# Folding products of 64 terms to 32: accumulating transfers in place of half of GpSimd's adds, and a new spread of gathers

## The diff under test

Of the pooled units, 25 before, six are left, all in the last tile. In each of the tiles 1, 2 and 3, fourteen units (220 pairs a tile, 480 pairs being in all the units of a tile beside their own pairs) are folded from 64 products to 32 by seven transfers that GpSimd issues, one for two units. A transfer reads the second halves of both units' products and adds them to the first halves in place; VectorE's multiply writes these units with the halves apart, so that each half is one run of up to 2 KB a partition. VectorE then reduces 32 products a pair, five units after the second of the two. The eleven product buffers become one tensor, which VectorE sets to zero at the start. The gathers of the tiles 2 and 3 are spread anew: three or four ahead of each transfer in the tiles 1 and 2. The transposes of a tile's third and fourth groups of rows move from its units 1 and 7 to its units 7 and 14. The sets of units that ScalarE sums are worked out from the last tile backwards, with the same weights.

```diff
-POOL_UNITS = ((), (33, 35, 37), (9, 14, 17, 21, 25, 29, 33), (5, 7, 9, 11, 14, 17, 20, 21, 23, 25, 27, 29, 31, 33, 35))
+POOL_UNITS = ((), (), (), (3, 5, 7, 12, 25, 33))
 POOL_LEVELS = (32, 16, 8)
+MOST_FOLDS = ((9, 11), (14, 15), (17, 20), (21, 23), (24, 27), (28, 31), (32, 35))
+FOLD_PAIRS = ((), MOST_FOLDS, MOST_FOLDS, MOST_FOLDS)
+HALF = UNIT_PAIRS * DIM // 2
 POOL_LAG = 5
-EARLY_GATHERS, GATHERS_EACH = (32, 32, 14, 0), (0, 0, 3, 0)
+EARLY_GATHERS, GATHERS_EACH = (32, 0, 11, 4), (0, 3, 4, 0)
+FOLDS = [(tile * UNITS + a, tile * UNITS + b) for tile in range(TILES) for a, b in FOLD_PAIRS[tile]]
+def fold_of(g):
+    return next((k for k, units in enumerate(FOLDS) if g in units), None)
...
 def share_sums():
-    sets = [set(range(UNITS))]
-    for tile in range(TILES):
+    sets = [set()]
+    for tile in reversed(range(TILES)):
...
-            if pooled(tile * UNITS + u):
-                dve += STEP_WEIGHT + pairs * POOL_LEVELS[-1] / DIM
-            elif u in sets[-1] and not ends and act + ACT_WEIGHT * pairs <= dve + STEP_WEIGHT + pairs:
+            if pooled(g) or fold_of(g) is not None:
+                dve += STEP_WEIGHT + pairs * (POOL_LEVELS[-1] / DIM if pooled(g) else 0.5)
+            elif u in sets[0] or not ends and act + ACT_WEIGHT * pairs <= dve + STEP_WEIGHT + pairs:
                 chosen.add(u)
                 act += ACT_WEIGHT * pairs
...
 def sums_behind(g):
-    after_last = range(g - POOL_LAG + 1, g) if g == TOTAL - 1 else []
-    own = [g - 1] if g > 0 and not pooled(g - 1) else []
-    found = own + [v for v in (g - POOL_LAG, *after_last) if pooled(v)] + [g] * (g == TOTAL - 1)
+    last = g == TOTAL - 1
+    due = range(g - POOL_LAG, g + 1 if last else g - POOL_LAG + 1)
+    own = [g - 1] if g > 0 and not pooled(g - 1) and fold_of(g - 1) is None else []
+    late = [v for v in due if pooled(v)]
+    late += [v for units in FOLDS if units[1] in due for v in units]
+    found = own + late + [g] * (last and g not in own and g not in late)
     return [v for v in found if not by_act(v)]
...
-ROWS_AT = {1: 2, 7: 3, 28: 0, 34: 1}
+ROWS_AT = {7: 2, 14: 3, 28: 0, 34: 1}
...
-        product = [sb(f"product{g}", [ROWS, UNIT_PAIRS * DIM]) for g in range(PRODUCT_BUFFERS)]
+        product = sb("product", [ROWS, PRODUCT_BUFFERS, UNIT_PAIRS * DIM])
...
+        def split_view(g):
+            n = UNITS_OF[g % UNITS][2]
+            halves = product[:, g % PRODUCT_BUFFERS, :].rearrange("p (c x) -> p c x", c=2)
+            return halves[:, :, 0:n * DIM].rearrange("p c (h i e) -> p h i c e", h=2, e=DIM // 2)
...
+            def fold(k):
+                a, b = sorted(g % PRODUCT_BUFFERS for g in FOLDS[k])
+                pool.wait_ge(product_ready, FOLDS[k][1] + 1)
+                width = max(UNITS_OF[g % UNITS][2] for g in FOLDS[k]) * DIM
+                pool.dma_start(product[:, a:b + 1:b - a, 0:width], product[:, a:b + 1:b - a, HALF:HALF + width],
+                               accum_op=ALU.add).then_inc(folded[k % 2], 16)
...
-                for u in POOL_UNITS[tile]:
-                    add_products(tile * UNITS + u)
-                    gather(begun, begun + GATHERS_EACH[tile])
-                    begun += GATHERS_EACH[tile]
+                for u in range(UNITS):
+                    g = tile * UNITS + u
+                    k = fold_of(g)
+                    if pooled(g):
+                        add_products(g)
+                    elif k is not None and g == FOLDS[k][1]:
+                        gather(begun, begun + GATHERS_EACH[tile])
+                        begun += GATHERS_EACH[tile]
+                        fold(k)
...
+            dve.memset(product[:, :, :], 0.0).then_inc(products_zeroed, 1)
+            dve.wait_ge(products_zeroed, 1)
...
+                k = fold_of(g)
+                if k is not None:
+                    dve.wait_ge(folded[k % 2], 16 * (k // 2 + 1))
+                    terms = split_view(g)[:, :, :, 0, :]
...
+                else:
+                    halves = factor.rearrange("p (i c e) -> p i c e", c=2, e=DIM // 2)
+                    done = dve.tensor_tensor(
+                        split_view(g), t_ps[g % T_BUFFERS][:, :, 0:width].rearrange(
+                            "p h (i c e) -> p h i c e", c=2, e=DIM // 2),
+                        halves.unsqueeze(1).to_broadcast([ROWS, 2, n, 2, DIM // 2]), ALU.mult)
```

More of the change, by code:

```diff
@@ L59, in first_unit @@
     return next(u for u, unit in enumerate(UNITS_OF) if unit[0] == m)
-POOL_UNITS = ((), (33, 35, 37), (9, 14, 17, 21, 25, 29, 33), (5, 7, 9, 11, 14, 17, 20, 21, 23, 25, 27, 29, 31, 33, 35))
+POOL_UNITS = ((), (), (), (3, 5, 7, 12, 25, 33))
 POOL_LEVELS = (32, 16, 8)
+MOST_FOLDS = ((9, 11), (14, 15), (17, 20), (21, 23), (24, 27), (28, 31), (32, 35))
+FOLD_PAIRS = ((), MOST_FOLDS, MOST_FOLDS, MOST_FOLDS)
+HALF = UNIT_PAIRS * DIM // 2
 POOL_LAG = 5
-EARLY_GATHERS, GATHERS_EACH = (32, 32, 14, 0), (0, 0, 3, 0)
-assert sum(a + b * len(c) for a, b, c in zip(EARLY_GATHERS, GATHERS_EACH, POOL_UNITS)) >= (TILES - 1) * FIELDS
+EARLY_GATHERS, GATHERS_EACH = (32, 0, 11, 4), (0, 3, 4, 0)
+assert sum(a + b * len(c) for a, b, c in zip(EARLY_GATHERS, GATHERS_EACH, FOLD_PAIRS)) >= (TILES - 1) * FIELDS
+FOLDS = [(tile * UNITS + a, tile * UNITS + b) for tile in range(TILES) for a, b in FOLD_PAIRS[tile]]
+assert all(not UNITS_OF[u][3] for pairs in FOLD_PAIRS for pair_of in pairs for u in pair_of)
 assert all(not UNITS_OF[u][3] for units in POOL_UNITS for u in units)
+def fold_of(g):
+    return next((k for k, units in enumerate(FOLDS) if g in units), None)
 def pooled(g):
@@ L100, in share_sums @@
                 dve += STEP_WEIGHT + pairs
-        sets.append(chosen)
-    return sets[1:]
+        sets.insert(0, chosen)
+    return sets[:-1]
 ACT_UNITS = share_sums()
@@ L324, in build @@
         product_ready = sem("product_ready")
+        products_zeroed = sem("products_zeroed")
         pool_added = sem("pool_added")
+        folded = [sem(f"folded{c}") for c in range(2)]
         act_summed = sem("act_summed")
@@ L350, in product_view @@
             width = n + extra
-            return product[g % PRODUCT_BUFFERS][:, 0:2 * width * DIM].rearrange("p (h i e) -> p h i e", h=2, e=DIM)
+            return product[:, g % PRODUCT_BUFFERS, 0:2 * width * DIM].rearrange("p (h i e) -> p h i e", h=2, e=DIM)
+        def split_view(g):
+            n = UNITS_OF[g % UNITS][2]
+            halves = product[:, g % PRODUCT_BUFFERS, :].rearrange("p (c x) -> p c x", c=2)
+            return halves[:, :, 0:n * DIM].rearrange("p c (h i e) -> p h i c e", h=2, e=DIM // 2)
         def own_pair(g):
@@ L356, in own_pair @@
             at = 2 * (n + 1) * DIM
-            return product[g % PRODUCT_BUFFERS][:, at:at + DIM]
+            return product[:, g % PRODUCT_BUFFERS, at:at + DIM]
         block = ctx.enter_context(nc.Block())
@@ L583, in _ @@
                 factor = emb[tile % 2][:, i0 * DIM:i0 * DIM + width]
[L584 to L587, removed]
+                if fold_of(g) is None:
+                    done = dve.tensor_tensor(
+                        product[:, g % PRODUCT_BUFFERS, 0:2 * width].rearrange("p (h x) -> p h x", h=2),
+                        t_ps[g % T_BUFFERS][:, :, 0:width],
+                        factor.unsqueeze(1).to_broadcast([ROWS, 2, width]), ALU.mult)
+                else:
+                    halves = factor.rearrange("p (i c e) -> p i c e", c=2, e=DIM // 2)
+                    done = dve.tensor_tensor(
+                        split_view(g), t_ps[g % T_BUFFERS][:, :, 0:width].rearrange(
+                            "p h (i c e) -> p h i c e", c=2, e=DIM // 2),
+                        halves.unsqueeze(1).to_broadcast([ROWS, 2, n, 2, DIM // 2]), ALU.mult)
                 if u == 0:
```

## The computation

```python
e = jnp.stack([tbl_0[ids[:, 0]], tbl_1[ids[:, 1]], ..., tbl_31[ids[:, 31]]], axis=1)   # [512, 32, 64]
rows, cols = np.triu_indices(32, k=1)                                                  # 496 pairs
p, q = e[:, rows, :], e[:, cols, :]
pij = jnp.einsum('bpe,dpe,bpd->bp', p, kernel, q)       # kernel [64, 496, 64]
z = pij @ W.T + b                                       # W [256, 496]
h = jnp.concatenate([z, dense_ctx], axis=1)             # dense_ctx [512, 16]
h = jnp.maximum(h @ W_top1 + b_top1, 0.0)               # 512
h = jnp.maximum(h @ W_top2 + b_top2, 0.0)               # 256
y = h @ W_top3                                          # [512, 1]
```

## Baseline

| what | value |
|---|---|
| time, median of 3 runs | 258.02 us (257.75 to 258.44) |
| profiled execution: its time, its span | 258.13 us, 256.3 us |
| busy: VectorE, TensorE, ScalarE, GpSimd | 210.8, 200.3, 197.3, 178.4 us |
| VectorE multiplies L584, 156 | 154.3 us busy |
| VectorE sums L571, 88 | 67.1 us busy |
| ScalarE sums L625, 776 pairs | 166.9 us busy |
| GpSimd adds L406, 75 (25 units of three) | 56.7 us busy |
| GpSimd gathers L394, 128 | 121.0 us busy, 38.9 us idle before them |
| VectorE's wait before its first multiply (L500 releases it) | 16.1 us |
| VectorE's waits for TensorE's products (L496) | 13.6 us in 17 waits, the longest 3.5 us |

### Profiler output for the unedited kernel

The page is one execution under the profiler, slowest core; times in us unless marked ns, Lnnn a source line. Parts: engine busy times, 40 slices in busy tenths (PEclk is TensorE's granted clock), DMA queues, the critical chain, the costliest instruction groups (busy, mean ns, idle before and its releaser), DMA issues.

```text
span 256.3 us, 4799 instructions
## 1 busy us (share of the span) xinstructions
PE 200.3 (78%) x952; PEld 100.0 (39%) x952; DVE 210.8 (82%) x252; ACT 197.3 (77%) x1746; POOL 178.4 (70%) x209
## 2 busy tenths in 40 slices
PE   0147596767865999988786999978758999999686
PEld 0024242222232455543333455433224545443465
DVE  0025979999999699999998978789999986999921
ACT  2007599999999869999989997987819688599511
POOL 5777777777777777777397788888850785699600
PEclk9999979999999799999999999979997999999858
DMA  4456789722211111111001110000000000000000
GB/s 102 128 169 210 254 289 354 197 44 45 44 44 36 29 28 27 26 28 27 10 3 26 27 23 15 17 18 17 15 15 0 3 4 0 1 3 1 0 0 3
DMA packets 9551, 14.61 MB, mean 57 GB/s; under 512 B 4129, under 2 KB 5265, under 8 KB 9522
## 3 DMA queue, kind: packets, MB, share of 16 engines
q1 hardware_dynamic: 5426, 10.10, 12.4%
q0 software_dynamic: 4096, 4.20, 8.1%
HBM read 14.28 MB, written 0.00 MB: 56 GB/s over the span
## 4 chain that ended last, share of the span: by engine, by line
POOL 42%; PE 30%; issue 16%; DVE 9%; DMA 2%; ACT 0%; DVEq 0%
POOL emb L394 34%; PE t_ps L496 18%; POOL product L406 8%; DVE product L584 5%; DVE pij L571 3%; PE job_ps L450 2%; PE job_ps L457 2%; PE job_ps L467 2%; PE t_ps L538 1%; PE job_ps L461 1%; DMA emb<-tbl,ids_sb 1%; DMA ids_sb<-ids 1%; PE job_ps L436 1%; PE act_ps L547 0%; PE job_ps L431 0%
## 5 line engine op out<-in xcount | busy, mean ns | idle before, releaser
L584 DVE TENSOR_TENSOR product<-t_ps,emb 128x1024 f32<-128x1024 f32 (+4 forms) x156 | 154.3, 1021 | 29.8 <-PE t_ps L500 16.1
L625 ACT ACTIVATE product<-product 128x64 f32<-128x64 f32 x776 | 166.9, 438 | 13.0 <-DVE product L584 13.0
L496 PE MATMUL t_ps<-k_sb,emb_t 64*128 64x512 f32 (+5 forms) x624 | 146.5, 573 | 23.8 <-DVE product L584 16.3
L625 ACT ACTIVATION_READ_ACCUMULATOR product<-product 128x1 f32 x776 | 159.6, 352 | 0.0
L394 POOL DMA_INDIRECT emb<-tbl,ids_sb x128 | 121.0, 946 | 38.9 <-issue 36.9
L496 PEld LDWEIGHTS t_ps<-k_sb,emb_t 64*128 64x128 f32 x624 | 56.0, 196 | 82.5 <-issue 68.1
L406 POOL TENSOR_TENSOR product<-product 128x512 f32<-128x512 f32 (+5 forms) x75 | 56.7, 762 | 23.7 <-DVE product L584 19.6
L571 DVE TENSOR_REDUCE pij<-product 128x16 f32<-128x1024 f32 (+5 forms) x88 | 67.1, 769 | 5.5 <-POOL product L406 5.5
L614 ACT COPY emb_t<-job_ps 128x512 f32<-128x512 f32 (+1 forms) x20 | 12.9, 644 | 25.7 <-PE job_ps L431 25.6
L431 PE MATMUL job_ps<-ident,emb 128*128 128x128 f32 x64 | 12.5, 311 | 23.8 <-DMA emb<-tbl,ids_sb 22.6
L628 ACT ACTIVATE product<-product 128x64 f32<-128x64 f32 x60 | 25.5, 431 | 3.1 <-DVE product L584 3.0
(11 more groups left out here) (42 smaller groups left out, 54.4 us busy)
## 6 DMA issues: line engine op xcount, KB each, us to landing
k_sb<-k_cols SPq DMA_DIRECT2D x4, 640.0 KB, 8.9
emb<-tbl,ids_sb POOLq DMA_INDIRECT x128, 2.4
k_sb<-k_cols SPq DMA_DIRECT2D x2, 576.0 KB, 4.2
k_sb<-k_cols SPq DMA_DIRECT2D x2, 554.5 KB, 4.5
k_sb<-k_cols SPq DMA_DIRECT2D x2, 469.5 KB, 5.3
k_sb<-k_cols SPq DMA_DIRECT2D x2, 448.0 KB, 4.0
k_sb<-k_cols SPq DMA_DIRECT2D x1, 555.0 KB, 6.2
w1z_sb<-w SPq DMA_DIRECT2D x1, 512.0 KB
```

Of the source, the lines that this page charges most:

```text
L496: done = pe.matmul(t_ps[g % T_BUFFERS][:, half, 0:width], rows[own, m, :], k_sb[own, at:at + width], start=True, stop=True)
L584: done = dve.tensor_tensor(product[g % PRODUCT_BUFFERS][:, 0:2 * width].rearrange("p (h x) -> p h x", h=2), t_ps[g % T_BUFFERS][:, :, 0:wi ...
L625: done = act.activation(terms, terms, ACT.Copy, accum_out=act_ps[:, at:at + 1])
```

## On the chip

The kernel now needs 5.0% more time.

The changed kernel takes 269.86 us (median, 269.44 to 270.48) against 257.88 us: a ratio of 1.0497, 95% interval 1.0455 to 1.0538. It is 12 us slower. The ratios leave disturbed runs out and the medians don't; where they differ the ratio is the better guide.)

A forecast was written before the change was run, and what follows sets the result against it. The prediction took the kernel to be bound by VectorE's work plus the places where GpSimd or a gather holds it up. Its terms, -5 - 6 + 3 us, gave 250 us, range 243 to 263 us.

The forecast's parts named there:

- VectorE's sums would fall by 5 us: First term, VectorE's pair sums: -27.7 - 5.1 + 27.9 = -5 us, if ScalarE keeps 776 pairs.
- Idle time would fall by 6 us: Second term, VectorE's waits for gathers in tile 1 and behind GpSimd in tiles 2 and 3: -6 us.
- 57 us less of adds: GpSimd's relief, said to free about half of VectorE's GpSimd-paced idle time, some 4 us over tiles 2 and 3.
- TensorE as the cap: In a GpSimd-paced stretch of tile 2, TensorE, busy 26.8 of 28 us, was said to cap the idle-time gain.
- Transposes at unit 14: In tile 1, they should free most of VectorE's 2.9 us idle while it waits for gathers at unit 7.
- Tile 3 would gain some 3 us of VectorE work: Term against the gain: tile 3 loses most of its deep folds, adding some 3 us of VectorE work.
- The zeroing would hide: At the start, zeroing the product buffers should fit in VectorE's first wait of 16.1 us.
- A transfer would end 5 to 7 us after the product: At the folded units, landing some 5 to 7 us after the product, while five units last about 7.5 us.
- the route to 264 us: Slower case: transfers at half rate or queued behind gathers stall VectorE 0.5 to 1 us at each of 21; slower 0.25.

## Looking back

### Why the prediction was wrong

The prediction was 250 us with a range of 243 to 263 us and 0.68 for faster. The kernel took 269.86 us, 12.0 us more than before. The main cause of the loss is idle time of VectorE, 34.9 us instead of 19.2 between its first and its last multiply, against 4.0 us less work; 24.3 us of it are waits for TensorE's products, 13.6 before. Two parts of the change caused most of it, about equally. One is the new sharing of sums, which often puts ScalarE's units in neighbouring pairs instead of every other one: with tile 0 alone shared as before (228 of its pairs on ScalarE and not 236) the kernel took 264.14 us (ratio to the kernel before 1.0257, the changed kernel's 1.0497). The other is the transfers: with them left out it took 266.07 us (ratio 1.0273). With the transfers left out, tile 0 shared as before and each folded sum right behind the next multiply, it took 258.10 us (ratio 1.0016). What the new sharing costs in the tiles 1 to 3 was not measured by itself. Of the 6.5 us that tile 3 alone grew, 2.2 us went when it was folded by GpSimd as before, with ScalarE's pairs moved along; how the rest is shared out is open.

Point by point:

- **VectorE's sums would fall by 5 us, ScalarE keeping 776 pairs.** Right in kind: 67.1 us busy became 59.9, at 678 ns for a half-length sum, and ScalarE did keep 776 pairs; but VectorE's busy time as a whole, multiplies and sums, fell only from 207.0 to 203.0 us. The count of pairs was taken for the whole of the change to ScalarE. Which units they are was not looked at, and this is the step that failed first. The prediction has no term for tile 0, where nothing is folded, and it became 3.1 us longer: ScalarE waited 4.6 us there for products, 0.6 us with the old sharing.
- **Idle time would fall by 6 us.** This is the step that failed most: it rose by 15.7 us. GpSimd was to have 57 us less of adds, which is all of them; 11.7 us of adds stayed and the transfers' issue took 27.3 us, so that its busy time fell only from 178.4 to 162.7 us. VectorE's waits for folded sums did not become shorter (5.5 us for adds before, 6.8 us for transfers after), and the second half of tile 2, paced by GpSimd before, went only from 32.7 to 29.8 us. Nor is it won where GpSimd is out of the way. In the kernel without transfers, with tile 0 shared as before and the folded sums at once, that half took 24.6 us. But ScalarE, with 23.1 us of work in it, comes out behind, and the next tile's first half, where TensorE has the pieces of the last tile's network as well, waits for it: the first halves of the tiles 2 and 3 took 32.4 and 31.6 us there, 27.2 and 25.6 before (29.8 and 29.8 in the changed kernel). The prediction named TensorE as the cap and still took the gain; what TensorE and ScalarE had to do together took back more than the gain.
- **Transposes at unit 14 would free most of 2.9 us in tile 1.** Wrong in its effect. TensorE's wait of 2.2 us for the gathers of tile 1 did go, but waits of 1.6 us and 1.2 us for ScalarE's copies came in its place, and tile 1's first half went from 28.5 to 30.6 us. With the transposes put back at the units 1 and 7, and the gathers spread to suit, in the kernel without transfers, with tile 0 shared as before and the folded sums at once, 258.10 us became 255.47. That the later places add TensorE's work where it has least room is the likely reason; it is not shown by itself.
- **Tile 3 would gain some 3 us of VectorE work.** Right: 45.9 to 48.8 us busy. But the 5 us that the sums were to save had been counted over all four tiles, tile 3's shallower folds among them, so the sum took these 3 us a second time; without them it gives 247 us, further from the result. The other 3.6 us of that tile's 6.5 are idle time.
- **The zeroing would hide.** Right: 9.4 us long, and the first multiply starts 0.2 us later.
- **A transfer would end 5 to 7 us after the product, just in time for the sum five units later.** Right for one transfer alone: 1.3 us of issue, and 5.2 us from the start of issue to landing. Wrong for the queue. GpSimd works in order and has four gathers of 1.25 us ahead of each transfer in tile 2; one multiply there ended at 178.9 us, the issue of its transfer began at 183.3 us, and the data landed at 188.5 us, 9.6 us after the product. VectorE waited 6.8 us in all. This was the route to 264 us that the prediction named, with 7 waits in place of 21, and it is worth 4 to 6 us.

The Trainium skill, page "DMA: Bandwidth & Descriptors", section "Anatomy of one DMA — SWDGE (gpsimd) path", gives about 2.0 us plus the bytes at 436 GB/s for a transfer issued by GpSimd, which for 512 KB would be an estimate of 3.2 us. The trace has 5.2 us from the start of the issue to landing, 3.9 us of it behind the 1.3 us of issue, for a transfer that also adds; the measurement decides.

TensorE's clock went along with the idle time. In tile 0 the granted clock was 0.87 of full speed where it was 0.97 before and 0.98 with tile 0 shared as before; a granted clock of 0.87 is a mix of stretches at 2.4 GHz and at 1.2 GHz, and TensorE's busy time in that tile was 46.1 us against 43.6 and 41.7. In the kernels without transfers and with the folded sums at once, the same return to the old sharing left tile 0's clock where it was (0.94 and 0.93), and tile 0 became 1.1 us shorter instead of 3.4. The Trainium skill, page "TensorE: Matmul & The Clock Gate", section "HAM oscillation — how this bites in real kernels", describes a kernel whose waits for data in every turn of its loop bring the slow clock back; this trace agrees in direction, but no run here separates the clock from the waits that go with it.

### What to carry to other kernels

Where three engines are each busy over 80% of a stage, moving work off a fourth gains little by itself: sum each engine's work by half tile, and see which one has no slack in the next stretch before the gain is counted. A shared-out list of work must be read by its order, not only by its totals; with one tile's sums shared in the new order, and eight of its pairs more on ScalarE, the kernel took 5 to 6 us longer, much of it in the next tile. And an asynchronous transfer's latency is counted from the end of what its issuer has to issue ahead of it: 5.2 us became 9.6 us behind four gathers.

### What the runs showed that was not expected

- A wait at a tile's start was not bought off by asking later: moved from unit 5 to unit 8, it came back as 2.2 us for another copy in the same queue, and the kernel without transfers, with tile 0 shared as before and the folded sums at once, went from 258.10 to 260.50 us.
- Work left over crosses tiles. Tile 0's sharing alone changed tile 1, whose sharing is the same, from 58.5 to 53.9 us, more than tile 0 itself (64.0 to 60.7 us).
- 21 accumulating transfers of 512 KB within SBUF at 80 to 130 GB/s in their stretches left VectorE's multiplies and sums at their old lengths (1218 ns against 1215, 1208 against 1209).
